# Digit histograms as products of small one-hots, and the moved values on the low one-hot

**Profiler page.** How to read it: one execution, slowest core, us unless ns; L and a number is a source line. 1 busy time by engine, 2 the same in 40 slices (tenths; PEclk the granted TensorE clock), 3 DMA queues, 4 the chain that set the end, 5 groups by cost and what they waited for, 6 DMA issues and landing times. The chain is left out here.

```text
span 2896.0 us, 66765 instructions
## 1 busy us (share of the span) xinstructions
PE 2345.8 (81%) x14667; PEld 1750.3 (60%) x14667; DVE 2526.1 (87%) x11087; ACT 1565.1 (54%) x5159; POOL 1654.4 (57%) x1641
## 2 busy tenths in 40 slices
PE   0767676677787778887599999999999969999997
PEld 0555555455555445554477777767777757777775
DVE  6799998799999899999799999999999967877776
ACT  0211111343443344445288898888888855555555
POOL 3777101455555555556366666666666647777775
PEclk9888988898989999999699999999999989999999
DMA  0455544455555545456366666666666645555553
GB/s 27 151 193 180 191 178 175 160 173 182 168 178 176 174 168 177 165 172 144 94 208 208 202 206 214 213 203 209 214 210 210 210 132 148 148 146 145 145 142 83
DMA packets 336728, 493.95 MB, mean 171 GB/s; under 512 B 52893, under 2 KB 248470, under 8 KB 336654
## 3 DMA queue, kind: packets, MB, share of 16 engines
q1 hardware_dynamic: 282062, 391.88, 41.4%
q0 software_dynamic: 54592, 101.31, 13.4%
HBM read 262.65 MB, written 235.32 MB: 172 GB/s over the span
## 5 line engine op out<-in xcount | busy, mean ns | idle before, releaser
L612 POOL DMA_INDIRECT xs<-in_x,trec x216 | 267.5, 1238 | 255.4 <-DMA trec<-trec_d 189.9
L1078 ACT ACTIVATE junk<-bank,neg_off 128x256 bf16<-128x256 f32 (+1 forms) x416 | 219.1, 527 | 355.7 <-PE bank L701 355.5
L612 POOL DMA_INDIRECT ya<-in_edge_attr,trec x216 | 205.9, 953 | 343.6 <-DMA ya_d<-ya 292.9
L1031 ACT ACTIVATE dT<-bank 128x512 f32<-128x512 f32 x196 | 117.0, 597 | 459.8 <-PE bank L698 459.8
L1484 DVE TENSOR_SCALAR mov<-iota,lohi,kst 128x196 f16<-128x196 f16 x1248 | 345.8, 345 | 0.0
L1134 ACT ACTIVATE dx<-ds,nm,rs 128x128 f32<-128x128 f32 x784 | 312.1, 483 | 5.8 <-DVE nm L1631 2.1
L612 POOL DMA_INDIRECT xd<-in_x,x_idx x196 | 187.1, 954 | 197.2 <-DVE as L1697 161.6
L698 PE MATMUL bank<-ident,dx 128*128 128x128 f32 x1568 | 242.7, 291 | 65.0 <-ACT dT L1031 39.3
L701 PE MATMUL bank<-mov,ohlo 128*128 128x392 f16 (+1 forms) x828 | 182.9, 307 | 134.6 <-DVE mov L1484 132.8
L701 PE MATMUL bank<-oh,ones 128*128 128x256 f16 (+1 forms) x806 | 205.3, 315 | 85.1 <-DVE oh L1392 84.9
L615 POOL DMA_INDIRECT x_d<-ax,last_idx x196 | 210.7, 1075 | 91.8 <-issue 73.7
(11 more groups left out here) (347 smaller groups left out, 6694.3 us busy)
## 6 DMA issues: line engine op xcount, KB each, us to landing
dx<-in_x SPq DMA_DIRECT2D x98, 512.0 KB
x_d<-dx SPq DMA_DIRECT2D x98, 512.0 KB, 2.7
x_nodes<-dx SPq DMA_DIRECT2D x98, 512.0 KB, 3.8
dx<-x_nodes SPq DMA_DIRECT2D x98, 512.0 KB, 4.3
out<-dx SPq DMA_DIRECT2D x98, 512.0 KB, 3.1
ya_d<-ya SPq DMA_DIRECT2D x54, 520.0 KB, 4.6
wt<-in_L_gnn_W_rel SPq DMA_DIRECT2D x216, 64.0 KB
prev_r<-prev_d SPq DMA_DIRECT2D x98, 128.0 KB
```

The costliest lines, as they stand in the source:

```text
L612: pool.indirect_dma_start(dst, None, table, bass.IndirectOffsetOnAxis(at, 0)).then_inc(s, 16)
L1031: return act.activation(dst, src, ACT.Copy)
L1078: act.activation(junk[:, t % 2, 0:width], rank_ps[t % 2][:, 0:width], ACT.Relu, bias=neg_off[:, 0:1], accum_out=rank[b.slot][:, t:t + 1]). ...
```

**Old kernel.**

| stretch of the span (us) | length | PE busy | DVE busy | ACT busy | POOL busy | granted clock of PE | DMA share |
|---|---|---|---|---|---|---|---|
| 145 to 290 (node stage) | 145 | 99.84 | 130.69 | 24.73 | 106.89 | 0.89 | 0.54 |
| 290 to 435 (node stage) | 145 | 102.21 | 130.96 | 25.94 | 13.42 | 0.88 | 0.50 |
| 869 to 941 (sorting stage) | 72 | 57.37 | 67.77 | 28.40 | 38.83 | 0.91 | 0.51 |
| 1086 to 1158 (sorting stage) | 72 | 57.56 | 67.86 | 31.70 | 36.37 | 1.00 | 0.52 |
| whole span | 2896 | 2345.8 | 2526.1 | 1565.1 | 1654.4 | 0.947 | |

**Task.**

```python
agg = segment_sum(x[src], dst * 16 + type) / max(count, 1)
x = layernorm(x + relu(einsum('nri,rio->no', agg, W_rel) + x @ W_root + bias))
h = relu(concat(x[src], x[dst], edge_attr) @ msg_W1 + msg_b1)
aggregated = segment_sum(h @ msg_W2 + msg_b2, dst)
u = relu(concat(x, aggregated) @ upd_W1 + upd_b1)
x = layernorm(x + layernorm_affine(x + u @ upd_W2 + upd_b2))
```

**Modification.** For the histograms each digit is split in two: the low digit into 16 by 16, the high one into 25 by 16. Four tables of one-hots are made before the loop, for all 196 columns at once, and TensorE adds up 196 products of 16 by 16 and 196 of 25 by 16 ahead of the loop. After the loop the two small histograms are spread on the diagonal of a wider table and summed with ones, which gives the flat histogram on every partition. In the moves, the three values are multiplied onto the one-hot over the low seven bits (128 wide) instead of onto the other one (196 wide), so a chunk has three products of 196 columns with a weight load each, where it had one of 392 and one of 196.

```diff
--- before.py
+++ after.py
@@ -63,6 +63,7 @@
     NI = HT // 4
     Q1, Q2 = HT // 8, 25
     HIGH = 392
+    TOP = 25
     assert EC * P >= E + 1 and E + R * (P - 1) <= HT * P and NU == NB and N <= LOW * (HIGH - 1)
     assert NI == Q1 + Q2 + 2 and Q2 * 8 >= EC
     N0 = EC // 4
@@ -164,9 +165,8 @@
         t_i = sb("t_i", [P, 4, EC], I32)
         ctype_f = sb("ctype_f", [1, HT])
         ctype = sb("ctype", [1, HT], I32)
-        hist_i = sb("hist_i", [P, 2, EC], I32)
-        hist_k = sb("hist_k", [P, 2, EC])
-        hkey = [sb(f"hkey{i}", [P, 2, 4]) for i in range(2)]
+        hist_i = sb("hist_i", [P, 4, EC], I32)
+        hist_k = sb("hist_k", [P, 4, EC])
         base1 = sb("base1", [P, LOW])
         base2 = sb("base2", [P, HIGH])
         scan1 = sb("scan1", [P, HIGH])
@@ -222,9 +222,12 @@
             with ExitStack() as here[0]:
                 wide_a = sb("wide_a", [P, R * EC])
                 wide_b = sb("wide_b", [P, R * HT])
+            with ExitStack() as here[0]:
+                parts = [sb(f"part{i}", [P, EC, a], F16) for i, a in enumerate((16, 16, TOP, 16))]
+                flat_h = [sb(f"flat_h{i}", [TOP, a * 16]) for i, a in enumerate((16, TOP))]
             here[0] = sorting
-            mov = [sb(f"mov{i}", [P, 4, 3 * EC], F16) for i in range(2)]
-            ohlo = [sb(f"ohlo{i}", [P, 8, P], F16) for i in range(2)]
+            ohhi = [sb(f"ohhi{i}", [P, 4, EC], F16) for i in range(2)]
+            ohlo = [sb(f"ohlo{i}", [P, 4, 3 * P], F16) for i in range(2)]
             xs = [sb(f"xs{i}", [P, 4, D]) for i in range(2)]
             xsT = sb("xsT", [P, 4 * P])
             wt = [sb(f"wt{i}", [P, 4, D]) for i in range(2)]
@@ -751,20 +754,9 @@
                     (more if t else first)(dY_ps[h][:, t * D:t * D + D], dT[:, h, t * P:t * P + P], w_root[:, :])
                 add_bias(dY_ps[h], 0).then_inc(d_y_ps, 1)
 
-
-            def count_digits(b, part):
-                pe.wait_ge(h_oh, b.n * 2 + part + 1)
-                for t in range(2 * part, 2 * part + 2):
-                    begin = isinstance(b.v, int) and b.n == 0 and t == 0
-                    (first if begin else more)(HIST1[:, 0:LOW], ones16[:, :], oh[0][:, t, 0:LOW])
-                    mm = (first if begin else more)(HIST2[:, 0:HIGH], ones16[:, :], oh[1][:, t, :])
-                mm.then_inc(h_ps, 1)
-
             def phase0(b):
-                count_digits(b, 0)
                 d_transpose(b.back(-1), 0)
                 d_transpose(b.back(-1), 1)
-                count_digits(b, 1)
                 d_root(b.back(-1), 0)
                 d_root(b.back(-1), 1)
 
@@ -772,7 +764,16 @@
                 d_transpose(At(0, 0), h)
             for h in range(2):
                 d_root(At(0, 0), h)
+
+            pe.wait_ge(h_oh, 1)
+            for c in range(EC):
+                (more if c else first)(HIST1[0:16, 0:16], parts[0][:, c, :], parts[1][:, c, :])
+                mm = (more if c else first)(HIST2[0:TOP, 0:16], parts[2][:, c, :], parts[3][:, c, :])
+            mm.then_inc(h_ps, 1)
             each(pe, N0, 2, 1, phase0)
+            pe.wait_ge(h_oh, 2)
+            first(HIST1[:, 0:LOW], ones[0:16, :], flat_h[0][0:16, :])
+            first(HIST2[:, 0:16 * TOP], ones[0:TOP, :], flat_h[1][:, :]).then_inc(h_ps, 1)
 
 
             def p_transpose(i):
@@ -818,10 +819,11 @@
                     return
                 pe.wait_ge(r_mov, b.n * 8 + t + 1 + chunks0)
                 begin = isinstance(b.v, int) and b.n == 0 and t == 0
-                m = mov[t // 4][:, t % 4, :]
+                low, high = ohlo[t // 4][:, t % 4, :], ohhi[t // 4][:, t % 4, :]
                 put = first if begin else more
-                put(perm_ps[0][:, 0:2 * EC], ohlo[b.slot][:, t, :], m[:, 0:2 * EC])
-                put(perm_ps[1][:, 0:EC], ohlo[b.slot][:, t, :], m[:, 2 * EC:3 * EC]).then_inc(r_moved, 1)
+                put(perm_ps[0][:, 0:EC], low[:, 0:P], high)
+                more(perm_ps[0][:, EC:2 * EC], low[:, P:2 * P], high)
+                put(perm_ps[1][:, 0:EC], low[:, 2 * P:3 * P], high).then_inc(r_moved, 1)
 
             def phase1(b, i, u, width, batches, chunks0):
                 v, w = u.back(-1), b.back(1)
@@ -1277,13 +1279,19 @@
             link(dve.tensor_reduce(ctype_f[:, :], by_chunk, AXX, ALU.add))
             link(ts(ctype[:, :], ctype_f[:, :], float(R - 1), None, ALU.min))
 
-            ts(hist_i[:, 0, :], dst_i[:, :], LOW - 1, None, ALU.bitwise_and)
-            link(ts(hist_i[:, 1, :], rec[:, :, 1], LOW - 1, None, ALU.add))
-            link(ts(hist_i[:, 1, :], hist_i[:, 1, :], 8, None, ALU.logical_shift_right))
-            cp(hist_k[:, 0, :], hist_i[:, 0, :])
+            ts(hist_i[:, 0, :], dst_i[:, :], 4, 15, ALU.logical_shift_right, ALU.bitwise_and)
+            ts(hist_i[:, 1, :], dst_i[:, :], 15, None, ALU.bitwise_and)
+            link(ts(hist_i[:, 2, :], rec[:, :, 1], LOW - 1, None, ALU.add))
+            link(ts(hist_i[:, 2, :], hist_i[:, 2, :], 8, None, ALU.logical_shift_right))
+            link(ts(hist_i[:, 3, :], hist_i[:, 2, :], 15, None, ALU.bitwise_and))
+            link(ts(hist_i[:, 2, :], hist_i[:, 2, :], 4, None, ALU.logical_shift_right))
+            cp(hist_k[:, :, :], hist_i[:, :, :])
             link(ts(t_f[:, 2, :], rec[:, :, 1], 0.0, 1000.0, ALU.is_equal, ALU.mult))
-            tt(hist_k[:, 0, :], hist_k[:, 0, :], t_f[:, 2, :], ALU.add)
-            link(ts(hist_k[:, 1, :], hist_i[:, 1, :], -1.0, None, ALU.add))
+            link(tt(hist_k[:, 0, :], hist_k[:, 0, :], t_f[:, 2, :], ALU.add))
+            for q, a in enumerate((16, 16, TOP, 16)):
+                ins = tt(parts[q][:, :, :], iota16[:, 0:a].unsqueeze(1).to_broadcast([P, EC, a]),
+                         hist_k[:, q, :].unsqueeze(2).to_broadcast([P, EC, a]), ALU.is_equal)
+            ins.then_inc(h_oh, 1)
 
             cp(w_i[:, 0, :], slot_i[:, 0, :])
             ts(w_i[:, 1, :], slot_i[:, 0, :], 3, None, ALU.logical_shift_right)
@@ -1377,24 +1385,7 @@
                               in1=beta[:, :], op0=ALU.mult, op1=ALU.add)
                 ins.then_inc(d_x1, 1)
 
-            def stage_digits(b):
-                if not b.within(0, N0):
-                    return
-                after(dve, h_oh, b.n * 2 - 2)
-                apart(dve)
-                cp(hkey[b.slot][:, :, :], hist_k[:, :, bass.ds(b.n * 4, 4)]).then_inc(r_staged, 1)
-
-            def digits(b, part):
-                dve.wait_ge(r_staged, b.n + 1)
-                after(dve, h_ps, b.n * 2 + part - 1)
-                for t in range(2 * part, 2 * part + 2):
-                    ts(oh[0][:, t, 0:LOW], iota16[:, 0:LOW], hkey[b.slot][:, 0, t:t + 1], None, ALU.is_equal)
-                    ins = ts(oh[1][:, t, :], iota16[:, :], hkey[b.slot][:, 1, t:t + 1], None, ALU.is_equal)
-                ins.then_inc(h_oh, 1)
-
             def phase0(b):
-                stage_digits(b.back(-1))
-                digits(b, 0)
                 d_inverse(b.back(1))
                 d_norm(b.back(1))
                 d_sum(b, 0)
@@ -1402,16 +1393,19 @@
                 d_bn(b, 0)
                 d_bn(b, 1)
                 d_aggr(b)
-                digits(b, 1)
-
-            stage_digits(At(0, 0))
+
             each(dve, N0, 2, 1, phase0)
 
 
-            dve.wait_ge(h_ps, 2 * N0)
-            for ps, base, width in ((HIST1, base1, LOW), (HIST2, base2, HIGH)):
-                link(scan(scan1[:, 0:width], one[:, 0:1].to_broadcast([P, width]), ps[:, 0:width], 1.0, ALU.mult, ALU.add))
-                ins = tt(base[:, 0:width], scan1[:, 0:width], ps[:, 0:width], ALU.subtract)
+            dve.wait_ge(h_ps, 1)
+            for ps, table, a in ((HIST1, flat_h[0], 16), (HIST2, flat_h[1], TOP)):
+                ins = tt(table[0:a, :].rearrange("k (a b) -> k a b", a=a), ident[0:a, 0:a].unsqueeze(2).to_broadcast([a, a, 16]),
+                         ps[0:a, 0:16].unsqueeze(1).to_broadcast([a, a, 16]), ALU.mult)
+            ins.then_inc(h_oh, 1)
+            dve.wait_ge(h_ps, 2)
+            for ps, base, at, width in ((HIST1, base1, 0, LOW), (HIST2, base2, 1, HIGH)):
+                link(scan(scan1[:, 0:width], one[:, 0:1].to_broadcast([P, width]), ps[:, at:at + width], 1.0, ALU.mult, ALU.add))
+                ins = tt(base[:, 0:width], scan1[:, 0:width], ps[:, at:at + width], ALU.subtract)
                 link(ins)
             dve.sem_inc(r_base, 1)
 
@@ -1479,11 +1473,10 @@
                 dve.wait_ge(r_pos, b.n + 1 + b0)
                 for t in some:
                     after(dve, r_moved, b.n * 8 + t - 7 + 8 * b0)
-                    ts(ohlo[b.slot][:, t, :], iota16[:, 0:P], lohi[:, 0, t:t + 1], None, ALU.is_equal)
                     for q in range(3):
-                        ins = ts(mov[t // 4][:, t % 4, q * EC:q * EC + EC], iota16[:, 0:EC], lohi[:, 1, t:t + 1],
-                                 kst[b.slot][:, 1 + q, t:t + 1], ALU.is_equal, ALU.mult)
-                    ins.then_inc(r_mov, 1)
```

(3 more changed lines are left out.)

**After the run.** Run time went down by 2.7%.

The changed kernel takes 2821.62 us (four runs, 2819.54 to 2823.96) against 2900.64 us: a ratio of 0.9725, 95% interval 0.9709 to 0.9742. It is 79 us faster; 2811 us was predicted.

The account below looks back on a forecast made before the run. VectorE was taken to bound the node and sorting stages. Loop -103, tables and digits +17, small products +35, flat histograms +4 and moves -42 sum to -89 us, so 2811 us, range 2770 to 2850.

Parts of the forecast that it names:

- The loop: Node stage: digit compares and staging copy leave VectorE; turns of 8.23 us become 6.0 to 6.2, over 49 turns -103 us.
- The tables of one-hots and the digits: Before the node-stage loop: VectorE builds small one-hots of 14,308 elements, +15.6 us, and extra digits, about 1 us.
- The 392 small products: TensorE ahead of the node-stage loop: 0.1 us per product, +39 us, less about 4 hidden.
- The flat histograms: Two flat products and their tables would add about 4 us.
- The moves: Sorting stage: a chunk falls from 0.89 to 0.79 us through narrower two-operation compares, over 416 chunks -42 us.
- The rival that would have made the kernel slower: Unoverlapped small products at 0.315 us each (123 us), turns held at 7.2 us by loads and TensorE: 2952 us; slower 0.04.

**Why the prediction was right, and which of its terms were off.**

The direction and the size held (2811 us predicted, 2821.62 measured), and the cause was the one that was named. **Most of the gain comes from the digit compares leaving VectorE's queue in the node stage, whose turns fell from 8.53 to 6.81 us.** With the new histograms and the old moves the kernel took 2840.85 us, 57.7 under the kernel before. With the compares alone put back into the changed kernel's loop, unread and without TensorE's counting products, it took 2873.49 us in its one run: 52 us of the gain were lost again, 48.6 of them in the node stage, whose turns rose to 7.75 us. So it was not TensorE's counting that mattered most. The other 0.78 us of a turn belong, by the trace of the kernel before, to the copy that staged the keys with its wait (9.0 and 11.4 us over the loop) and to sums that waited for root products queued behind the counting (16.2 us); no run separated these two.

That the total came within 11 us is partly luck, because the errors of its terms cancelled: the loop and the moves gave 41 us less than predicted, the small products cost 26 us less on the path to the first normalisation.

- **The loop: -103 us predicted, about -86 measured** (-84.0 with the flat histograms in it). The step that failed was the claim that 6.0 to 6.2 us a turn would be left once 2.33 us of compares and staging are taken from 8.23. Those compares had covered the round trip to ScalarE for the square root; without them VectorE waits for it 44 times, 23.2 us in 300. And the load of the next unit, issued right behind two stores of 512 KB, now comes late: TensorE waits 41.0 us for it in the same stretch, which VectorE mostly doesn't feel yet (its sums wait 6.3 us for TensorE). With the root left out the kernel gained only some 11 us, because 11.4 us of the wait moved to the sums. With the sums ahead of the normalisation and the load ahead of the stores VectorE's wait for the root went, TensorE's waits for the load fell to 28.5 us with none over 1.3, the turn came to 6.07 us and the kernel to 2800.64 us. So VectorE's work does fit into 6.1 us, but the change alone did not reach it. What part TensorE's clock had in this is open: in the changed kernel 28 turns to 313.44 us, at a granted clock of 0.74, took 6.89 us each and the next eight, at 0.85, 6.54; GpSimd's scatters end at the same point. (The turn of 8.23 us was also one of the shorter ones: they alternate, and the mean was 8.53. From the mean the same step would have forecast some 15 us more.)
- **The tables of one-hots and the digits: +17 us predicted, 16 measured.** The four compares took 15.27 us; a compare of 3136 elements in the old trace, 3.43 us, gave the price.
- **The 392 small products: +39 us predicted (35 after what was to be hidden), 10.1 measured**, 25.8 ns each; the first normalisation came 25.2 us later, 9.4 more than the tables and digits account for. The step that failed was pricing them by a weight load of 128 columns, 0.1 us. These load 16 or 25 columns and stream 16. The Trainium skill, "TensorE: Matmul & The Clock Gate", section "LDWEIGHTS (loading the stationary operand)", has the load time go by the columns of the weights, and its section "Back-to-back issue gap" gives about 25 ns as the floor of a product of up to 64 columns. The trace agrees with both: a pair of load and product took 25.8 ns, and the mean length of a load rose from 88 ns at 16 columns to 95 at 25 (the loads overlap).
- **The flat histograms: +4 us predicted, 2.3 measured** (from 436.79 to 439.11 us).
- **The moves: -42 us predicted, -17.6 measured.** With the new moves alone the kernel took 2884.46 us, 14.1 less than before, and its sorting stage was 17.5 us shorter. The step that failed was the estimate of 0.20 us for a compare of 128 with two operations. It takes 0.223; one of 196 took 0.24. A third fewer elements saved 7%, so most of the price does not depend on the width. A chunk fell from 0.89 to 0.85 us, and 0.04 x 416 is 17 us. TensorE's extra product per chunk cost nothing that shows: VectorE is busy 66.0 and 68.2 us of two stretches of 72 in the sorting stage, TensorE 55.4 and 58.7.

The rival that would have made the kernel slower, small products at 0.315 us each and turns held at 7.2 us by loads and TensorE, was wrong on the first count by a factor of twelve. On the second it named a wait that is there, though the turns measured 6.81 us and VectorE waited longer for the root (23.2 us) than for TensorE (6.3 us).

**What to carry to other kernels.**

When work is taken from a bound engine, look at what it was covering there: the new turn was the engine's own work plus a round trip to another engine that the removed work had hidden, and cutting that wait alone bought less than half of it, because a late load stood right behind. The position of a load in the issuing engine's queue matters: with the sums ahead of the normalisation in both kernels, putting it ahead of two stores that wait for a later result moved the kernel by 109 us (2909.90 to 2800.64). Price narrow instructions by narrow ones, or by the distance between starts at two widths: here narrow products priced by a load of 128 columns came out four times too dear (0.1 us against 25.8 ns), and compares whose price was lowered with their width too cheap (0.20 us against 0.223).

**What the hardware showed that was not expected.**

GpSimd's scatters slowed down while VectorE made the tables. In the timeline of the changed kernel:

```profile
56.66 1.06 POOL L618 DMA_INDIRECT trec_d<-rec,t_i  x1 [0.30 <-issue]
...
58.02 3.15 POOL L618 DMA_INDIRECT trec_d<-rec,t_i  x1 [0.30 <-issue]
61.48 3.04 POOL L618 DMA_INDIRECT trec_d<-rec,t_i  x1 [0.30 <-issue]
64.83 4.86 POOL L618 DMA_INDIRECT trec_d<-rec,t_i  x1 [0.30 <-issue]
69.99 3.03 POOL L618 DMA_INDIRECT trec_d<-rec,t_i  x1 [0.30 <-issue]
...
73.33 0.97 POOL L618 DMA_INDIRECT trec_d<-rec,t_i  x1 [0.31 <-issue]
```

One scatter got through per compare of 3.4 or 5.3 us, where 0.97 us is usual. It cost nothing that shows, since the last scatter of the loop is issued at about 313 us, long before the node stage ends at 440. The Trainium skill, "SBUF — State Buffer", section "Who interferes with whom", says that a VectorE instruction with two inputs in SBUF holds up a GpSimd instruction that reads SBUF; these compares have two such inputs, the scatters read their indices there, and the trace agrees.

The small products cost the same at both levels of TensorE's clock. In the changed kernel the granted clock was 1.00 (2.4 GHz) up to 104 us and 0.50 (1.2 GHz) from 105 us, in the middle of them, and they took 10.06 us; with the root left out of the loop the clock stayed at 1.00 from 98 to 118 us, and they took 10.06 us as well. Wide work does feel the level: four transposes took 0.65 us at a granted clock of 1.00 and 1.11 at 0.50.

Over the node stage the granted clock fell from 0.88 and 0.89 before the change to between 0.74 and 0.77 from 160 to 310 us. With the load ahead of the stores, where the longest wait of TensorE for a load was 1.3 us and not 3.9, the granted clock was 0.90 and 0.93 from 118 to 318 us.
